# Token number written in the router step, and 28 expert weight buffers filled during attention, in a mixture-of-experts block

## The diff under test

The write of the token number, with its wait for the rows sent of batch b-2, moves from the end of `add_up` to the end of `top`, one pipeline step later; where it stood, a `drain` is left. `w_sb` gets 28 buffers in place of 8. The first 28 experts' weights are loaded in phase 1, four after each of seven rounds of zero stores, and not after it; in the main part of phase 2 experts 28 to 63 are then loaded 20 places behind, when buffers come free. Extra tiles use buffers 8 to 15. The room comes from `y`, which now shares its bytes with `probs` and `pT` of attention. The main part of phase 2 was a hardware loop of seven passes over eight experts (after eight written out) and is written out in full for all 64.

In the diff, cut below, `moments`, `row_moments`, `x_moments`, `root` and `top` appear as added lines only because they now stand ahead of the moved lines; they are the same apart from those.

```diff
 NB = 8
+NW = 28
+XW = 8
+XW_USES = sum(e % NW == XW for e in range(E))
+W_PER_BATCH = 4
...
         neg_max = sb("neg_max", [P, 4, 4])
-        probs = sb("probs", [P, 4, 512])
-        pT = sb("pT", [P, 4, 512])
+        shared = sb("shared", [P, NB, NT, D])
+        probs, pT = (shared[:, k * NB // 2:(k + 1) * NB // 2, :, :].rearrange("p j t n -> p j (t n)") for k in range(2))
...
-        w_sb = sb("w_sb", [P, NB, WCOLS])
...
-        y = sb("y", [P, NB, NT, D])
+        y = shared
...
-        w_loaded = [sem(f"w_loaded{j}") for j in range(NB)]
+        w_loaded = [sem(f"w_loaded{j}") for j in range(NW)]
...
-            def main(m, q, j):
-
-                if not isinstance(m, int) or m < E:
-                    load(m, q, j, NT, m, None, n_over)
-                if not isinstance(m, int) or 1 <= m <= E:
-                    up(m - 1, q if j >= 1 else q - 1, (j - 1) % NB, NT)
-                if not isinstance(m, int) or 2 <= m:
-                    down(m - 2, q if j >= 2 else q - 1, (j - 2) % NB, NT)
-
-            for m in range(NB):
-                main(m, 0, m)
-            with eng.Fori(1, E // NB) as q:
-                for j in range(NB):
-                    main(q * NB + j, q, j)
-            for m in range(E, E + 2):
-                main(m, m // NB, m % NB)
+            for m in range(E + 2):
+                if m < E:
+                    load(m, m // NB, m % NB, NT, m, None, n_over)
+                if 1 <= m <= E:
+                    up(m - 1, (m - 1) // NB, (m - 1) % NB, NT)
+                if 2 <= m:
+                    down(m - 2, (m - 2) // NB, (m - 2) % NB, NT)
...
+        def weights_of(n, q, j, nsub):
+
+            if nsub == NT:
+                return n % NW, (n // NW + 1) * 16
+            return XW + j, (q - E // NB) * 16 + (XW_USES + 1) * 16
+
         def load_weights(eng, e, j):
             eng.dma_start(w_sb[:, j, :], wexpert[bass.ds(e * P, P), :]).then_inc(w_loaded[j], 16)
...
             def clear(b):
                 for e in range(b * (E // B), (b + 1) * (E // B)):
                     sp.dma_start(rows_of(rows, e * REGION, NT), zeros[:]).then_inc(zero_stored, 16)
+                for e in range(b * W_PER_BATCH, min((b + 1) * W_PER_BATCH, NW)):
+                    load_weights(sp, e, e)
 
             run_phase1(load_x=load_x, load_xb=load_xb, store=store, clear=clear)
 
-            for e in range(NB):
-                load_weights(sp, e, e)
             sp.wait_ge(table_ready, 1)
...
-                own_weights = not (isinstance(n, int) and n < NB)
-                if e is None:
-                    own_weights = j in SP_LOADS or isinstance(n, int) and n < E + AHEAD
-                if e is None and own_weights:
+                own_weights = e is None and (j in SP_LOADS or isinstance(n, int) and n < E + AHEAD)
...
                 if own_weights:
 
                     wait(sp, down_ready, n - (NB - 1))
-                    load_weights(sp, e, j)
+                    load_weights(sp, e, XW + j)
+                if nsub == NT and n >= NB and n - NB + NW < E:
+
+                    wait(sp, down_ready, n - (NB - 1))
+                    load_weights(sp, n - NB + NW, (n - NB + NW) % NW)
...
-                        load_weights(act, e, ahead_j)
+                        load_weights(act, e, XW + ahead_j)
...
@@ -733,58 +736,60 @@
                 wait(dve, xn2_ready, b - 1)
                 v.tensor_tensor(x2[:, b % 2, :, :], psM[0][:].rearrange("p (t n) -> p t n", t=NT), xb[:, b % 2, :, :],
                                 ALU.add).then_inc(x2_ready, 1)
+                dve.drain()
...
+            def top(b):
+                dve.wait_ge(logits_ready, b + 1)
+
+                wait(dve, exp_ready, b)
+                v.reduce_max(neg_top[:], psM[0][:, 0:NT * E].rearrange("p (t e) -> p t e", t=NT), AX.X,
+                             negate=True).then_inc(top_ready, 1)
+
                 for t in range(NT):
                     wait(dve, sent[b % 2][t], b // 2 * TOPK * 16)
                 v.tensor_copy(row_sb[:, b % 2, :, ID].bitcast(I32), token[:])
                 dve.drain()
                 v.tensor_scalar(token[:], token[:], float(S), None, ALU.add)
-
```

More of the change, by code:

```diff
@@ L156, in moe_block @@
         N_OVER, MAIN, OV_E, OV_ROW = 0, 1, 1 + E, 1 + E + OVW
-        w_sb = sb("w_sb", [P, NB, WCOLS])
+        w_sb = sb("w_sb", [P, NW, WCOLS])
         xt = sb("xt", [P, NB, NT, ROW])
@@ L429, in clear @@
                     sp.dma_start(rows_of(rows, e * REGION, NT), zeros[:]).then_inc(zero_stored, 16)
+                for e in range(b * W_PER_BATCH, min((b + 1) * W_PER_BATCH, NW)):
+                    load_weights(sp, e, e)
             run_phase1(load_x=load_x, load_xb=load_xb, store=store, clear=clear)
-            for e in range(NB):
-                load_weights(sp, e, e)
             sp.wait_ge(table_ready, 1)
             def load(n, q, j, nsub, e, extra_no, n_over):
-                own_weights = not (isinstance(n, int) and n < NB)
-                if e is None:
-                    own_weights = j in SP_LOADS or isinstance(n, int) and n < E + AHEAD
-                if e is None and own_weights:
+                own_weights = e is None and (j in SP_LOADS or isinstance(n, int) and n < E + AHEAD)
+                if own_weights:
                     e = sp.value_load(table[0:1, bass.ds(extra_no + OV_E, 1)], min_val=0, max_val=E - 1)
@@ L735, in add_up @@
                                 ALU.add).then_inc(x2_ready, 1)
-                for t in range(NT):
-                    wait(dve, sent[b % 2][t], b // 2 * TOPK * 16)
-                v.tensor_copy(row_sb[:, b % 2, :, ID].bitcast(I32), token[:])
                 dve.drain()
-                v.tensor_scalar(token[:], token[:], float(S), None, ALU.add)
             def moments(source, c0):
@@ L787, in top @@
                              negate=True).then_inc(top_ready, 1)
+                for t in range(NT):
+                    wait(dve, sent[b % 2][t], b // 2 * TOPK * 16)
+                v.tensor_copy(row_sb[:, b % 2, :, ID].bitcast(I32), token[:])
+                dve.drain()
+                v.tensor_scalar(token[:], token[:], float(S), None, ALU.add)
             def choose(b, part):
@@ L1099, in up @@
             def up(n, q, j, nsub):
-                pe.wait_ge(w_loaded[j], q * 16 + 16)
+                w, w_count = weights_of(n, q, j, nsub)
+                pe.wait_ge(w_loaded[w], w_count)
                 pe.wait_ge(xtT_ready, n + 1)
@@ L1105, in up @@
                         last = mm(psG[j % 2][:, gu * SLOTS:gu * SLOTS + nsub * P],
-                                  w_sb[:, j, c * 2 * F + gu * F:c * 2 * F + (gu + 1) * F],
+                                  w_sb[:, w, c * 2 * F + gu * F:c * 2 * F + (gu + 1) * F],
                                   xtT[:, j % 2, c, 0:nsub * P], start=(c == 0), stop=(c == 1))
@@ L1114, in down @@
                 wait(pe, y_act, n - 1 if nsub == NT else E)
+                w, _ = weights_of(n, q, j, nsub)
                 for a in range(nsub):
                     last = mm(psY[a][j % 2][:, 0:D], hid[:, j % 2, a * P:(a + 1) * P],
-                              w_sb[:, j, 4 * F:4 * F + D], start=True, stop=True)
+                              w_sb[:, w, 4 * F:4 * F + D], start=True, stop=True)
                 last.then_inc(down_ready, 1)
```

## The program it belongs to

```python
x = x + _L0_attn_ref(_layernorm(x), w_q, w_kv, w_proj, b_proj)       # 16 heads of 16, one k/v head, rotary, causal
x = x + _L0_ffn_ref(_layernorm(x), router_weight, gate_up_proj, down_proj)

# _L0_ffn_ref
probs = jax.nn.softmax(x @ router_weight.T, axis=-1)                  # [2048, 64]
top_v, top_i = jax.lax.top_k(probs, 8)
comb = comb.at[jnp.arange(T)[:, None], top_i].add(top_v)
# for every expert, summed:
gate, up = jnp.split(x @ w_gu.T, 2, axis=-1)                          # 256 -> 2 x 128
y = jax.nn.silu(gate) * up @ w_d.T                                    # 128 -> 256
acc = acc + c[:, None] * y
```

## Baseline

| | before |
|---|---|
| median of 3 runs | 684.71 us (679.4 to 686.52) |
| profiled execution, its own time | 683.73 us |
| its span | 681.5 us |
| mean granted clock of TensorE | 0.904 |
| busy: PE, DVE, ACT, POOL | 505.0, 289.1, 278.2, 394.9 us |
| DMA | 139.84 MB, mean 205 GB/s |
| `w_sb<-wexpert` | 74 issues of 384.0 KB by SyncE, 15 by ScalarE |
| `rows<-zeros` | 64 issues of 321.0 KB |
| POOL scatters `rows<-row_sb` | 128, mean 965 ns |
| POOL adds `<-y,xt` | 114 + 39, mean 1552 and 1554 ns |

### Profiler output for the unedited kernel

One profiled execution on the slowest core, in us unless ns is written; L12 is line 12 of the kernel. 1 busy time (PEld: TensorE's weight loads), 2 busy tenths in 40 slices (PEclk: granted clock), 3 DMA queues, 4 the chain that ended last, 5 costly groups with the idle time before them and its releaser, 6 DMA issues.

```text
span 681.5 us, 12711 instructions
## 1 busy us (share of the span) xinstructions
PE 505.0 (74%) x3181; PEld 359.9 (53%) x3181; DVE 289.1 (42%) x910; ACT 278.2 (41%) x695; POOL 394.9 (58%) x336
## 2 busy tenths in 40 slices
PE   6899997795949488625798879797979878577700
PEld 3455654362616255312686767676757656456500
DVE  3577886684847477540132223222223222223300
ACT  2687885573737365210243334333334332122200
POOL 1201238264553764777187888878788878654630
PEclk9999999796969799956899989999999998797855
DMA  8914294729181755873599999999999999998767
GB/s 285 332 31 146 57 252 150 217 73 269 59 257 65 221 179 177 251 273 134 159 191 244 269 242 269 249 263 247 268 259 252 275 220 246 234 237 220 168 108 162
DMA packets 93373, 139.84 MB, mean 205 GB/s; under 512 B 9488, under 2 KB 77328, under 8 KB 92816
## 3 DMA queue, kind: packets, MB, share of 16 engines
q1 hardware_dynamic: 62416, 88.11, 41.8%
q0 software_dynamic: 28752, 45.30, 33.1%
q10 hardware_dynamic: 2160, 5.90, 2.6%
HBM read 70.07 MB, written 73.40 MB: 211 GB/s over the span
## 4 chain that ended last, share of the span: by engine, by line
DMA 29%; PE 21%; issue 18%; POOL 17%; DVE 7%; DVEq 2%; ACT 2%; SPq 1%; POOLq 1%; ACTq 0%
DMA acc<-y,xt 14%; POOL rows L504 7%; POOL acc L523 6%; DMA xt<-rows 6%; PE psS L919 5%; PE psS L1105 4%; DMA rows<-row_sb,slot_ix 4%; DMA out_dram<-y,xt 3%; PE psS L923 2%; DMA out_dram<-acc 2%; PE psS L937 2%; POOL out_dram L523 2%; PE psO L963 1%; PE psM L996 1%; PE psM L1096 1%
## 5 line engine op out<-in xcount | busy, mean ns | idle before, releaser
L523 POOL DMA_INDIRECT acc<-y,xt x114 | 176.9, 1552 | 62.1 <-issue 28.8
L1105 PE MATMUL psS<-xtT,w_sb 128*128 128x256 f32 (+1 forms) x712 | 156.1, 365 | 0.9 <-issue 0.4
L504 POOL DMA_INDIRECT rows<-row_sb,slot_ix x128 | 123.5, 965 | 54.6 <-issue 43.3
L1105 PEld LDWEIGHTS psS<-xtT,w_sb 128*128 128x128 f32 x712 | 123.0, 201 | 15.1 <-issue 3.8
L875 DVE TENSOR_TENSOR hid<-gate,psS 128x256 f32<-128x256 f32 (+1 forms) x89 | 34.1, 384 | 184.0 <-ACT gate L663 178.7
L558 ACT ACTIVATE probs<-psS,neg_max 128x128 f32<-128x128 f32 (+1 forms) x256 | 85.2, 441 | 54.5 <-DVE neg_max L692 54.2
L1096 PE MATMUL psM<-consts_sb,xt 128*128 128x128 f32 x306 | 53.5, 293 | 59.3 <-DMA xt<-rows 58.9
L919 PE MATMUL psS<-kbd,qT 64*128 64x512 f32 x192 | 58.0, 681 | 46.7 <-DVE pT L700 44.0
L648 ACT COPY xtT<-psM 128x512 f32<-128x512 f32 (+1 forms) x89 | 46.7, 526 | 107.6 <-PE psM L1096 106.5
L1096 PEld LDWEIGHTS psM<-consts_sb,xt 128*128 128x128 f32 x306 | 35.3, 146 | 86.9 <-DMA xt<-rows 60.3
L487 POOL TENSOR_TENSOR qk<-rot_a,rot_b 128x272 f32<-128x272 f32 x16 | 12.5, 778 | 113.7 <-DVE rot_b L724 113.6
(11 more groups left out here) (130 smaller groups left out, 603.4 us busy)
## 6 DMA issues: line engine op xcount, KB each, us to landing
w_sb<-wexpert SPq DMA_DIRECT2D x74, 384.0 KB, 5.3
rows<-zeros SPq DMA_DIRECT2D x64, 321.0 KB, 6.6
xt<-rows SPq DMA_DIRECT2D x64, 321.0 KB, 4.5
w_sb<-wexpert ACTq DMA_DIRECT2D x15, 384.0 KB, 5.6
acc<-zeros SPq DMA_DIRECT2D x18, 256.0 KB, 5.7
out_dram<-acc POOLq DMA_DIRECT2D x4, 1024.0 KB, 9.8
xt<-rows SPq DMA_DIRECT2D x25, 160.5 KB, 4.0
x_sb<-x SPq DMA_DIRECT2D x8, 256.0 KB, 3.9
```

The source lines that it names most:

```text
L504: nc.gpsimd.indirect_dma_start(rows, bass.IndirectOffsetOnAxis(ap=slot_ix[:, par, t, k:k + 1], axis=0), row_sb[:, par, t, :], None).then_i ...
L523: nc.gpsimd.indirect_dma_start(acc[ACC_OF[j]], bass.IndirectOffsetOnAxis(ap=xt[:, j, a, ID:ID + 1].bitcast(U32), axis=0), y[:, j, a, :], N ...
L1105: last = mm(psG[j % 2][:, gu * SLOTS:gu * SLOTS + nsub * P], w_sb[:, j, c * 2 * F + gu * F:c * 2 * F + (gu + 1) * F], xtT[:, j % 2, c, 0:n ...
```

## Measured

Faster: a run takes 4.2% less time than it did.

The kernel after takes 654.25 us (median of 5 runs, 653.08 to 660.09) against 684.87 us before; the ratio is 0.9575, with a 95% interval of 0.9516 to 0.9634 (the two medians alone give 0.955). Timed again later on one chip with another kernel it took 657.15 us (median of 6), ratio 0.961 (0.9561 to 0.966). Of its eleven runs seven lie between 653.07 and 655.03 us and four between 659.27 and 660.94, and both of its profiles are of the longer kind (660.09 us with a span of 658.3, and 660.94), so what a profile of it shows may be more than its median pays.

What follows compares the result with a forecast made beforehand. VectorE was taken to hold the attention loop and GpSimd to pace the main stage. From 684.7 us it took 32 (token write), 4 (main stage) and 3 (extra tiles), giving 645.7; it predicted 645 us, range 634 to 656.

Steps and rivals of the forecast that it cites:

- VectorE's wait for sent rows: Attention, token write after x2: up to 8.4 us idle per batch; moving the write into the router step takes off 32 us.
- about 29: Attention: with the stall gone, a batch of 37 us becomes one of 29 us.
- DMA becomes nearly full but should fit: Attention: moving 28 x 384 KB of weights there adds 6 us of DMA a batch, to a DMA 0.55 busy.
- 4 us in the main part: Main experts: loop ends and earlier adds give 4 us; twenty loads fewer relieve DMA but not GpSimd.
- 3 us in the extra tiles: Extra tiles after the main experts: loads stay and DMA is full in them; a gain of 3 us was booked.
- the engine that sets the pace: Main stage: GpSimd bounds it, 27 steps with their issue filling 49.4 of 50 us.
- The feared end on the slower side: Whole kernel: DMA filled in attention and instruction waits in main code give 701 us; slower by over 1% had chance 0.02.
- half of the gain goes: Attention, slower case: zeros and weights fill DMA and eat half of the 32 us, leaving 16 us.
- waits 0.5 us per expert for instructions: Main experts, slower case: unrolled code waits on a full DMA, 0.5 us for each of 64 experts, 32 us.

## Afterwards

### Why the prediction was right in its outcome and wrong in two of its steps

**The cause of the gain.** The prediction said that VectorE's wait for sent rows, some 8 us in each of four batches, lies on the path of attention, and that moving the write half a loop later, when its rows are sent, takes out 32 us. It holds. With the token write moved alone and all else as before, the kernel took 648.03 us against 683.71, 35.7 us less; with all of the change but this one the time was that of before, ratio 0.9993 (0.9962 to 1.0023), with the wait back at 34.0 us. So the main cause of the measured 30.6 us is the moved token write, all of it and more. The mechanism was right, the term slightly small: in the profiles 33.4 us come out ahead of the first row load (324.7 to 291.3). A batch takes 28.4 us where about 29 was forecast; the wait had been about 8 us out of 37.4. Why the rows are sent by then has a reason that the prediction did not name: ScalarE writes into the same buffer ahead of the router step and has the same wait. The move thus leaves that wait alone with ScalarE, about 10 us later than VectorE had it, and it mostly finds it met there (1.0 us of waiting between 90 and 285 us in the first profile of the kernel after, 8.7 us in the second).

Between 90 and 285 us TensorE waited 43.0 us for VectorE's copies before and 13.1 us after. With these waits it was busy 72% of the time from 120 to 240 us and its granted clock was 0.84; after the change it was busy 91% of the time from 120 to 200 us and the clock was 1.00, its 2.4 GHz level. With only the token write put back it was 0.84 again. The Trainium skill, "TensorE: Matmul & The Clock Gate", in "What's actually happening", says that a hardware monitor sets the clock by how busy TensorE has been lately. The trace agrees.

**First step that failed: "DMA becomes nearly full but should fit".** As a volume it fits: DMA went to 0.94 and 0.89 busy in two stretches of 40 us, and the kernel with the same 28 loads in another order took 648.23 us, which the token write alone (648.03) matches. What was left out is the order in the one program of SyncE. The four weight loads of a round stand ahead of the load of `xb`. Their issue took 5.47 us, and `xb`, the input for the residual, went out that much later behind the zero stores. GpSimd has 16 sends and five short steps in a loop of 28.4 us; it stood still for 6.76 us (8.12 in a second profile) inside that row of sends, and the sends after it all come later: the last one starts at 294.2 us, against 287.7 with the loads behind `xb`. Putting the weight loads behind `xb` and changing nothing else brought 657.15 us down to 648.23, ratios 0.961 (0.9561 to 0.966) and 0.9501 (0.946 to 0.9541). In the profiles the wait on `xb` makes 3.9 and 5.3 us of this. In the slow loop of 37 us the same wait of 8.3 us cost nothing that can be measured, as GpSimd stood idle for 10.05 us in that place anyway. It came onto the path because the moved token write had used up this idle time: from 191 us to its last send GpSimd has no other wait over 0.4 us.

The Trainium skill, "DMA: Bandwidth & Descriptors", in "Queues, rings and completion order", says that SyncE has one ring on each DMA engine, whose descriptors are taken in the order of the ring. By that rule a small load issued behind four weight loads would also queue behind their data. No run here shows this: `xb` landed 10.0 and 13.1 us after the end of its issue behind the weights, and 10.7 us directly behind the zero stores, so bulk data was ahead of it in either order, and what is shown is the earlier issue, by 5.6 us.

**Second step that failed: 4 us in the main part and 3 us in the extra tiles.** The prediction named GpSimd as the engine that sets the pace, with two steps of 1.85 us for each expert, and then still booked 7 us. The runs show none. With all of the change but the token write the ratio was 0.9993 (0.9962 to 1.0023), so buffers, early weights and written-out code together gave at most 2.6 us there; and the kernels with the weights behind `xb` (648.05 and 648.23 us) equal the token write alone (648.03).

The profiles say no more. From the first load of rows to the end the kernel before took 356.8 us, that with the token write alone 354.1, with the main part written out besides 354.2, with the weights behind `xb` 354.9 and 355.3, with all but the token write 351.8, and the kernel after 361.3 and 357.6. Two profiles of one kernel are 3.7 us apart here, so differences of this size can't be read from one profile each. The 128 steps of GpSimd in the main part took 248.6 us before and 250.3 and 249.4 after. In them two small effects run against each other. Steps 81 to 112 took 59.6 us after against 61.7 before (62.6 and 61.0 in the two other kernels with 8 buffers), near their own limit of 59.3 (32 times 1.552 plus 0.30); no more weights are loaded by then. The first 80 steps took 160.3 and 158.2 us against 153.7, and 155.9 and 156.4 with the weights behind `xb`; 156.1 with the main part written out on 8 buffers, 154.8 with the token write alone and the loop kept. So what the emptier DMA gives late is lost early, and the loss is there in every kernel with the written-out code; that this code is its cause was not shown, as the timed difference, 651.12 against 648.03 us, lies within the intervals. In the extra tiles the loads are the same ones as before, and the adds there take 65.7 and 64.0 us after, 65.0 before.

**The sum.** The forecast took off 32 us for the token write, 4 for the main part and 3 for the extra tiles. Against it the measured terms are -35.7 for the token write, 0 for buffers and loop within some 3 us, and +6 (first timing, 654.25 against 648.03) to +9 us (side by side) for the place of the weight loads. The total was thus off by 9 us and not by more because the first term was 3.7 us larger than forecast. It stayed inside the range of 634 to 656 us by 1.75 us; the second timing, 657.15 us, is just above it. That the total lies inside owes something to luck, with one term booked that is not there and one paid that was not booked.

**The feared end on the slower side.** The prediction's way to a slower kernel was that the sends land late under zeros and weights and half of the gain goes, and that the written-out code waits 0.5 us per expert for instructions. As a whole it did not come: with the early weights in place and the token write put back, the stall was 34.0 us against 33.6. But a trace of the late sends is there. In the second profile of the kernel after the sends took 6.9 us to land in the median and 11.2 at most (90 to 240 us; 3.5 and 8.2 before, 4.1 and 5.6 in the first profile). ScalarE waited 3.43 us for them before it wrote its rows; TensorE and then VectorE stood behind it, and that batch took 32.6 us and not 28.4:

```profile
157.95 1.09 ACT L581 ACTIVATE row_sb<-x,shift,rstd 128x256 f32<-128x256 f32 x2 [3.43 <-DMA rows<-row_sb,slot_ix]
...
162.61 0.44 DVE L722 TENSOR_TENSOR rot_a<-psM,cos_sb 128x272 f32<-128x272 f32 x1 [4.42 <-issue]
```

Neither profile with the weights behind `xb` has such a wait, so part of what the order is worth may be these sends and not `xb`; how much was not measured. Nor is such a wait tied to the early weights alone: with only the token write moved, ScalarE waited 3.0 us once as well, at 211 us.

### What to carry to other kernels

When a change shortens a loop, look at once at what else is in it: a wait that fell into idle time in the longer loop is on the path in the shorter one. Bulk loads that are moved into a spare stretch should be issued behind the small load that the next step needs, since the issuing engine works through them one by one even when the bandwidth fits. Where an engine's own steps set the pace, as GpSimd's adds here, relief for DMA is worth only the difference to those steps.

### What the runs showed of the hardware that was not expected

- An issue takes longer in a burst. One weight load took SyncE 0.35 us to issue in the main part of the kernel before (441.90 us), and 5.47 us for four, 1.37 us each, behind eight zero stores in attention (2.67 us for the first four, at 29.32 us). A load of `xb` took 0.51 us behind the weights and 1.37 us directly behind the zeros. The time of a burst on the issuing engine is thus not its count times the time of one.
- In both profiles of the kernel after the granted clock of TensorE fell for some us near the start, and in none of the six of the others. The windows of the kernel after in its second profile, then of the kernel with the weights behind `xb`:

```profile
22.00:26.00 4.00, 4.00 (x13) 0.88 (x10) 1.29 (x2) 0.87 (x4) 0.00 (x0) 0.68 1.02 334
26.00:30.00 4.00, 3.23 (x21) 2.61 (x20) 3.36 (x9) 3.72 (x15) 0.38 (x1) 1.00 1.08 295
```

```profile
22.00:26.00 4.00, 3.23 (x16) 1.62 (x15) 3.24 (x6) 2.70 (x10) 0.00 (x0) 1.00 0.99 296
26.00:30.00 4.00, 4.00 (x26) 2.80 (x24) 3.06 (x10) 3.19 (x11) 1.84 (x3) 1.00 1.09 311
```

The first x2 then comes at 61.3 us and not at 59.1, so about 2 us of the 8.9 between these two kernels go with this. TensorE had been busy 2.02 and 2.03 of the 4 us before, against 2.00 to 2.30 in the six profiles in which it did not fall. The weight loads can't have done it, as the first goes out at 29.3 and 29.5 us, behind the fall. Why it fell stays open; both profiles that have it are of the longer executions of that kernel, and its shorter ones were not profiled.
- Of the 10.9 us between these two kernels at the first row load 5.3 are the wait on `xb`, and 5.6 lie ahead of it: 2.1 from the start, and most of the rest the one batch around 160 us in which ScalarE waited for late sends. The first profile of the kernel after has no such batch and comes 6.5 us late: 3.9 in the wait on `xb` and 2.4 ahead of it.
